# First and last (block, expert) pair with fixed weights; block 0 and b1 by one-hot products on TensorE

**Trace summary.** The page is one execution under the profiler, slowest core; times in us unless marked ns, Lnnn a source line. Parts: engine busy times, 40 slices in busy tenths (PEclk is TensorE's granted clock), DMA queues, the critical chain, the costliest instruction groups (busy, mean ns, idle before and its releaser), DMA issues.

```text
span 81.4 us, 2031 instructions
## 1 busy us (share of the span) xinstructions
PE 62.4 (77%) x694; PEld 44.4 (55%) x694; DVE 43.2 (53%) x157; ACT 33.4 (41%) x91; POOL 32.1 (39%) x53
## 2 busy tenths in 40 slices
PE   4969998840699778655327999999999999998400
PEld 2235544210448453312007888888999999997300
DVE  5237899999987867999703023433324222232100
ACT  4324795750002259800000553444555666665000
POOL 6206896519001458238778400000000165544630
PEclk9999999999857999999555559999999999999996
DMA  0999999000005131605987989978867798401100
GB/s 16 276 304 307 291 291 240 1 0 0 0 0 137 39 94 57 198 3 153 246 323 249 309 277 354 337 279 256 302 240 246 267 242 267 177 32 36 60 32 0
DMA packets 13689, 14.11 MB, mean 173 GB/s; under 512 B 984, under 2 KB 9456, under 8 KB 13680
## 3 DMA queue, kind: packets, MB, share of 16 engines
q1 hardware_dynamic: 12896, 12.29, 49.1%
q0 software_dynamic: 640, 1.57, 6.8%
q10 hardware_dynamic: 144, 0.13, 0.8%
HBM read 8.49 MB, written 1.57 MB: 124 GB/s over the span
## 4 chain that ended last, share of the span: by engine, by line
PE 48%; DVE 27%; DMA 6%; POOL 5%; issue 4%; DVEq 3%; SPq 2%; ACT 1%; ACTq 0%
PE ps L883 19%; PE ps L899 16%; DVE inv L495 8%; DMA x_sb<-in_x_dram 6%; PE ps L804 3%; PE ps L728 3%; DVEq L230 2%; DVE xn L482 2%; DVE stats L461 2%; DVE kf L490 2%; POOL mv L282 2%; PE ps L733 2%; PE ps L893 2%; PE ps L862 2%; POOL rstd L282 1%
## 5 line engine op out<-in xcount | busy, mean ns | idle before, releaser
L439 ACT ACTIVATE hid<-ps,pair_b 128x128 f32<-128x128 f32 x60 | 17.2, 369 | 23.5 <-PE ps L883 23.5
L883 PE MATMUL ps<-pair_sxT,w_sb 128*64 128x128 f32 x240 | 17.2, 293 | 0.6 <-DVE pair_sxT L699 0.6
L361 POOL DMA_INDIRECT out_dram<-acc,order x8 | 7.8, 972 | 24.1 <-DVE acc L707 24.1
L899 PE MATMUL ps<-w_sb,hid 128*64 128x128 f32 x240 | 16.5, 282 | 0.3 <-ACT hid L439 0.3
L733 PE MATMUL ps<-ones 128*128 128x512 bf16 x38 | 12.0, 438 | 5.1 <-DVE inv L495 2.7
L883 PEld LDWEIGHTS ps<-pair_sxT,w_sb 128*64 128x64 f32 x240 | 15.0, 150 | 0.9 <-DVE pair_sxT L699 0.9
L707 DVE SCALAR_TENSOR_TENSOR acc<-ps,share,acc 128x128 f32 x15 | 5.3, 351 | 16.5 <-PE ps L899 16.5
L899 PEld LDWEIGHTS ps<-w_sb,hid 128*64 128x64 f32 x240 | 13.6, 142 | 0.5 <-ACT hid L439 0.5
L355 POOL DMA_INDIRECT acc<-x_rows,order x8 | 7.9, 990 | 5.1 <-DVE order L633 2.9
L733 PEld LDWEIGHTS ps<-ones 128*128 128x128 bf16 x38 | 3.4, 106 | 9.6 <-DVE inv L495 3.2
L693 DVE COPY sxT<-ps 128x128 f32<-128x128 f32 x8 | 2.3, 291 | 8.3 <-PE ps L728 5.8
(11 more groups left out here) (131 smaller groups left out, 86.5 us busy)
## 6 DMA issues: line engine op xcount, KB each, us to landing
w_sb<-in_w_dram SPq DMA_DIRECT2D x15, 256.0 KB, 4.3
w_sb<-w_all SPq DMA_DIRECT2D x15, 256.0 KB, 4.4
w_all<-in_w_dram SPq DMA_DIRECT2D x4, 512.0 KB, 7.2
c_sb<-in_ctx_dram SPq DMA_DIRECT2D x2, 256.0 KB, 4.1
x_sb<-in_x_dram SPq DMA_DIRECT2D x2, 256.0 KB, 4.5
x_rows<-x SPq DMA_DIRECT2D x2, 256.0 KB, 2.5
x_rows<-xn SPq DMA_DIRECT2D x2, 256.0 KB, 2.3
vcr_sb<-in_vcr_params_dram SPq DMA_DIRECT2D x1, 212.5 KB, 4.9
```

Of the source, the lines that this page charges most:

```text
L361: pool.indirect_dma_start(out=out_rows, out_offset=bass.IndirectOffsetOnAxis(ap=order[:, b:b + 1].bitcast(U32), axis=0), in_=acc[:, b, 0:D ...
L439: last = act.activation(hid[:, i % HIDS, c, :], ps[i % HRING][:, c * P:(c + 1) * P], ACT.Gelu, bias=pair_b1[:, i, c:c + 1])
L883: mm = pe.matmul(ps[i % HRING][j * HALF:(j + 1) * HALF, c * P:(c + 1) * P], w1_sb[:, i, c * P + j * HALF:c * P + (j + 1) * HALF], pair_sxT ...
L899: mm = pe.matmul(to[j * HALF:(j + 1) * HALF, 0:D], hid[:, i % HIDS, c, j * HALF:(j + 1) * HALF], w2_sb[:, i, c, :], start=False, stop=(c = ...
```

**Starting point.**

- median of the timed runs: 82.93 us
- profiled execution: time / span: 83.24 us / 81.4 us
- PE, DVE, ACT, POOL busy: 62.4, 43.2, 33.4, 32.1 us
- mean granted TensorE clock: 0.907
- first weight fetch of a pair begins (L267): 36.53 us
- rows of the second block are turned (L728): 42.23 us
- weights of the third pair are fetched from (L267): 42.40 us
- first `hidden` (L883) begins: 43.29 us
- the chain of waits reaches the last scatter (L361): 77.01 us

**Computes.**

```python
x = x + tanh(g_xattn) * attention(ctx, ctx, layernorm(x))   # cumulative normalisation over the 16 heads
xn = layernorm(x)                                           # (1024, 128)
probs = softmax(xn @ Wr)                                    # Wr (128, 8)
e = argmax(probs); p_max = max(probs)
h = gelu(xn @ W1[e] + b1[e])                                # W1 (8, 128, 512), b1 (8, 512)
x = x + tanh(g_ffn) * p_max * (h @ W2[e] + b2[e])           # W2 (8, 512, 128)
```

**Change tried.**

- Pair 0 is always (block 0, expert 0) and pair 14 always (block 7, expert 7), so their W1 is loaded at the start and their W2 is read from the resident copy `w2_all`; the fetches by expert number are left for pairs 1 to 13. The wait of the fetches on gathered rows stands before pair 3 and is for blocks 1 and 2.
- Block 0's turned rows are made by 16 products of `xn2` with one-hot masks `first_slot` (`bring_first`) and copied by ScalarE; the gathers go in the order 1, 2, 3, 0, 4 to 7. The expert and block numbers are worked out before the slot masks.
- b1 of the pairs comes from one product with a one-hot mask (`b1_pick`) in place of three VectorE operations.
- The turns of blocks 1 to 7 are two products of 64 columns each. `keep_warm` issues 17 products in place of 4 ahead of the attention output, and 3 in place of 2 behind its first half. The splitting of b2 on GpSimd comes before the second `rstd`.

```diff
-    AHEAD = 6
+    AHEAD, WRING = 6, 8
     SXTS = 3
     HALF = P // 2
-    WARM, WARM_START = 4, 7
+    WARM, WARM_START = 17, 7
+    LAST = PAIRS - 1
     PARTS = 3
-    TURNED = 2
+    TURNED = 3
     B2_ROWS = 96
+    B1_ROWS = E * FC
...
+        first_slot = sb("first_slot", [P, NT, P])
...
+            sp.dma_start(w1_sb[:, 0, :], w1[0:1, :, :].rearrange("o d f -> d (o f)")).then_inc(w1_fixed_in, 16)
+            sp.dma_start(w1_sb[:, LAST, :], w1[E - 1:E, :, :].rearrange("o d f -> d (o f)")).then_inc(w1_fixed_in, 16)
...
-            for i in range(PAIRS):
+            for i in range(1, LAST):
                 e = expert_of(sp, i)
-                if i == 2:
-                    sp.wait_ge(rows_in[0], 16)
+                if i == 3:
                     sp.wait_ge(rows_in[1], 16)
+                    sp.wait_ge(rows_in[2], 16)
                 if i >= AHEAD:
                     sp.wait_ge(h_ps, i - AHEAD + 1)
-                sp.dma_start(w1_sb[:, i, :], w1[bass.ds(e, 1), :, :].rearrange("o d f -> d (o f)")).then_inc(w1_in[i], 16)
+                sp.dma_start(w1_sb[:, i, :], w1[bass.ds(e, 1), :, :].rearrange("o d f -> d (o f)")).then_inc(w1_in[i % WRING], 16)
...
+            pool.wait_ge(xb_done, NH)
             pool.wait_ge(b2_in, 16 * PARTS)
             pool.tensor_copy(b2_high[:], b2_sb[:]).then_inc(b2_high_done, 1)
...
             pool.wait_ge(b2_parts_done, PARTS)
+            for h in range(NH):
+                rstd(h, mv2[:, h * TH:(h + 1) * TH, 1], rstd2[:, h * TH:(h + 1) * TH], mv2_done, eps2_done, rstd2_done)
+
             pool.wait_ge(x1_written, 16 * NH)
             pool.wait_ge(xn2_written, 16 * NH)
             pool.wait_ge(order_done, 1)
-            for b in range(NT):
+
+            for b in (1, 2, 3, 0, 4, 5, 6, 7):
                 pool.indirect_dma_start(
...
+            act.wait_ge(b1T_ps, 1)
+            act.activation(b1T[:], ps[7][0:B1_ROWS, P:2 * P], ACT.Copy).then_inc(b1T_done, 1)
...
+            act.wait_ge(first_ps, 1)
+            act.activation(sxT[:, 0, :], ps[6][:, 0:P], ACT.Copy).then_inc(first_done, 1)
+            act.wait_ge(b1_ps, 1)
+            act.activation(pair_b1[:].rearrange("p i c -> p (i c)"), ps[4][:, 0:PAIRS * FC], ACT.Copy)\
+                .then_inc(pair_b1_done, 1)
             act.wait_ge(pair_b1_done, 1)
...
+            dve.wait_ge(past_made, 1)
+            dve.tensor_tensor(begun[:], pair_past[0:B2_ROWS, :, :],
+                              begin[0:B2_ROWS, :].unsqueeze(1).broadcast_to(pe_), ALU.is_gt).then_inc(begun_done, 1)
             dve.wait_ge(placed_done, 1)
             dve.reduce_sum(pos[:], placed[:], AX_X).then_inc(pos_done, 1)
+            dve.wait_ge(begun_done, 1)
+            dve.reduce_sum(begun_no[:], begun[:], AX_X).then_inc(begun_no_done, 1)
             dve.wait_ge(pos_done, 1)
...
+            pick = [B1_ROWS, PAIRS, FC]
+            dve.wait_ge(b1_expert_made, 1)
+            dve.wait_ge(chunk_made, 2)
+            dve.scalar_tensor_tensor(b1_pick[:], begun_no[0:B1_ROWS, :].unsqueeze(2).broadcast_to(pick), b1_expert[:],
+                                     b1_chunk[:].unsqueeze(1).broadcast_to(pick), ALU.is_equal, ALU.mult)\
+                .then_inc(b1_pick_done, 1)
             dve.wait_ge(order_ps, 1)
             dve.tensor_copy(order[:], ps[7][:, 0:NT]).then_inc(order_done, 1)
-            dve.wait_ge(begun_done, 1)
-            dve.reduce_sum(begun_no[:], begun[:], AX_X).then_inc(begun_no_done, 1)
-            dve.wait_ge(begun_no_done, 1)
-            dve.tensor_scalar(pair_expert[:], begun_no[0:1, :], 1.0, None, ALU.subtract).then_inc(expert_done, 1)
-
-            dve.scalar_tensor_tensor(pair_block[:], pair_no[0:1, :], 1.0, begun_no[0:1, :], ALU.add, ALU.subtract)\
-                .then_inc(block_done, 1)
+            for t in range(NT):
+                dve.tensor_scalar(first_slot[:, t, :], column_no[:], pos[:, t:t + 1], 0.0, ALU.add, ALU.is_equal)\
+                    .then_inc(first_slot_done, 1)
+            dve.wait_ge(block_done, 1)
+            blocks = [0, block_of_pair(dve, 1)]
...
-            dve.tensor_tensor(of_expert[:], begun_no[:].unsqueeze(2).broadcast_to(pe_),
-                              expert_no[:].unsqueeze(1).broadcast_to(pe_), ALU.is_equal).then_inc(of_expert_done, 1)
-            dve.wait_ge(of_expert_done, 1)
-            dve.tensor_tensor(b1_masked[:], of_expert[:].unsqueeze(2).broadcast_to([P, PAIRS, FC, E]),
-                              b1_sb.rearrange("p e c -> p c e").unsqueeze(1).broadcast_to([P, PAIRS, FC, E]),
-                              ALU.mult).then_inc(b1_masked_done, 1)
-            dve.wait_ge(b1_masked_done, 1)
-            dve.reduce_sum(pair_b1[:], b1_masked[:], AX_X).then_inc(pair_b1_done, 1)
+            def copy_sxt(b):
+                dve.wait_ge(sxT_ps, b)
+                dve.tensor_copy(sxT[:, b, :], ps[6 + b % 2][:, 0:P]).then_inc(sxT_done, 1)
+
+            def place_sxt(i, b):
+                if i > SXTS:
+                    dve.wait_ge(h_ps, i - SXTS + 1)
+                dve.wait_ge(first_done, 1)
+                dve.wait_ge(sxT_done, min(i, NT - 1))
+                dve.tensor_copy(pair_sxT[:, i % SXTS, :], sxT[:, bass.ds(b, 1), :].rearrange("p o s -> p (o s)"))\
+                    .then_inc(pair_sxT_done, 1)
+
+            def residual(i, b):
+                at = slice(b, b + 1) if i in (0, LAST) else bass.ds(b, 1)
+                here = acc[:, at, 0:D].rearrange("p o d -> p (o d)")
+                if i:
+                    dve.wait_ge(res_done, i)
+                else:
+                    dve.wait_ge(rows_in[0], 16)
+                dve.wait_ge(e_ps, i + 1)
+                dve.scalar_tensor_tensor(here, ps[HRING + i % ERING][:, 0:D], share[:, i:i + 1], here,
+                                         ALU.mult, ALU.add).then_inc(res_done, 1)
+
+            for i in range(1, TURNED):
+                copy_sxt(i)
+                place_sxt(i, blocks[i])
+                blocks.append(block_of_pair(dve, i + 1))
             dve.wait_ge(gates_ps, 1)
             dve.reduce_sum(slot_gate[:], ps[5][:, 0:PARTS * NT].rearrange("p (k b) -> p b k", k=PARTS), AX_X).then_inc(slot_gate_done, 1)
...
+            turn(ps[7][0:B1_ROWS, P:2 * P], vcr_sb[:, 3 * D + E + 1:]).then_inc(b1T_ps, 1)
...
-            keep_warm(2, 7)
+            keep_warm(3, 7)
...
+            def bring_first():
+                pe.wait_ge(xn2_done, NT)
+                for t in range(NT):
+                    pe.wait_ge(first_slot_done, t + 1)
+                    for j in range(2):
+                        mm = pe.matmul(ps[6][j * HALF:(j + 1) * HALF, 0:P], xn2[:, t, j * HALF:(j + 1) * HALF],
+                                       first_slot[:, t, :], start=(t == 0), stop=(t == NT - 1))
+                mm.then_inc(first_ps, 1)
...
             def turn_sx(b):
                 pe.wait_ge(rows_in[b], 16)
-                if b >= 2:
-                    pe.wait_ge(sxT_done, b - 1)
-                turn(ps[6 + b % 2][:, 0:P], acc[:, b, D:2 * D]).then_inc(sxT_ps, 1)
+                if b == 2:
+                    pe.wait_ge(first_done, 1)
+                if b > 2:
+                    pe.wait_ge(sxT_done, b - 2)
+                for j in range(2):
+                    mm = pe.matmul(ps[6 + b % 2][j * HALF:(j + 1) * HALF, 0:P],
+                                   acc[:, b, D + j * HALF:D + (j + 1) * HALF], ident[:], start=True, stop=True)
+                mm.then_inc(sxT_ps, 1)
             def hidden(i):
-                pe.wait_ge(pair_sxT_done, i + 1)
-                pe.wait_ge(w1_in[i], 16)
+                if i in (0, LAST):
+                    rows = sxT[:, NT - 1 if i else 0, :]
+                    if i:
+                        pe.wait_ge(sxT_done, NT - 1)
+                    else:
+                        pe.wait_ge(first_done, 1)
+                    pe.wait_ge(w1_fixed_in, 16 * 2)
+                else:
+                    rows = pair_sxT[:, i % SXTS, :]
+                    pe.wait_ge(pair_sxT_done, i)
+                    pe.wait_ge(w1_in[i % WRING], 16 * (i // WRING + 1) if i % WRING else 16)
                 for c in range(FC):
                     for j in range(2):
                         mm = pe.matmul(ps[i % HRING][j * HALF:(j + 1) * HALF, c * P:(c + 1) * P],
                                        w1_sb[:, i, c * P + j * HALF:c * P + (j + 1) * HALF],
-                                       pair_sxT[:, i % SXTS, :], start=True, stop=True)
+                                       rows, start=True, stop=True)
                 mm.then_inc(h_ps, 1)
             def result(i):
                 if i >= ERING:
                     pe.wait_ge(res_done, i - ERING + 1)
+                if i == 2:
+                    pe.wait_ge(pair_b1_done, 1)
+                if i == 3:
+                    pe.wait_ge(slot_gate_done, 1)
+                weights = w2_all[:, E - 1 if i else 0, :, :] if i in (0, LAST) else w2_sb[:, i, :, :]
```

(87 more changed lines are left out.)

7 lines of the change are left out of this document (1 added, 6 removed).

**Predicted.** VectorE's chain was taken to bound up to 35 us, then gathered rows, then TensorE from the first hidden product; 5.9 - 0.6 + 0.2 + 0.1 = 5.6 us off 82.9 gives 77.3 us, range 75.4 to 79.4.

**Outcome.** Faster: a run takes 5.4% less time than it did.

The changed kernel took 78.94 us (median of 4, 77.98 to 80.38) beside 83.09 us before (median of 4, 82.58 to 83.72): ratio 0.946, 95% interval 0.934 to 0.958. The profiled execution took 79.04 us with a span of 77.2 us, against 81.4 us before. Medians here are over all executions, while a ratio leaves out the executions more than 1.5% above the fastest of their kernel.

A forecast was written before the change was run, and what follows sets the result against it.

The forecast's parts named there:

- a shorter hole between the sorting and the pairs: Between the VectorE chain, up to 35 us, and TensorE's hidden products: the change was to act on the wait there.
- Block 0 without a gather: After the cast of order: 16 products replace block 0's gather, ending near 37.2 us; hidden 0 runs from 37.5 to 38.5.
- Behind that it waits for gathered rows: From 35 us to the first hidden product: the kernel before was said to wait for gathered rows; no size of its own.
- the first products of the pairs, 5.9 us of the sum: Pairs 0 to 2: hidden 1 at 41.0 and hidden 2 at 43.2 in place of 49.12, a gain of 5.9 us.
- The clock: First products: at half clock from 43 to 48 us before; hidden 0 was to keep it up; no gain of its own.
- Late weights for pair 3, 0.6 us: Pair 3: weights held back until block 2 is there come near 46, wanted at 45.4; 0.6 us given back.
- The front: Ahead of order: 17 warm products raise the clock for about 0.5 us, as VectorE binds; earlier block numbers take 0.4 back.
- the 0.1 us of the forecast: Ahead of order: the gain entered in the sum for warm products (about 0.5 us) against earlier block numbers (0.4 back).
- The tiled turns, 0.2 us: The rest of the pairs: the old pace, with 0.2 us less for the tiled turns.
- The forecast's other case, 83.5 us: Pairs 0 to 3: TensorE waits, half clock for three more pairs, about 1.9 us each, plus late weights: 83.5; slower 0.02.

**Why the prediction was right on direction and high on size.**

The prediction was 77.3 us (75.4 to 79.4), faster; 78.94 us was measured. The forecast gain was 5.6 us, the measured one 4.15. The main cause of the outcome is what it said, a shorter hole between the sorting and the pairs: the third hidden product follows the cast of the sorted order by 10.05 us in place of 14.18, which is 4.13 of the 4.2 us by which the profiled executions differ. What made that up is less simple than it said, and only in part shown: block 0's products make about 1 us of it, and the rest came with less VectorE work ahead of the first product, a new order of work on TensorE, a higher clock and earlier weight fetches together.

- **Block 0 without a gather: right in kind.** The first hidden product started at 38.72 us in place of 43.29. With block 0's rows gathered again and all else kept the kernel took 80.24 us, 1.3 more than the changed one, without an interval; 1.0 of it lies behind the cast of the order. So this part is about a quarter of the gain.
- **"Behind that it waits for gathered rows": only half of the wait.** In the kernel before, block 0's rows were turned at 39.70 us and copied only at 42.56: VectorE was first busy with the b1 work (37.5 to 39.4) and then with the loads of three block numbers (40.20 to 42.5), and the chain of waits goes through these. Block 1's rows came at 42.23. With block 0's rows still gathered and the rest of the change in place, the first hidden product followed the cast by 5.93 us in place of 8.35, and by 4.26 in the changed kernel. The prediction has no term for this work of VectorE behind the cast.
- **The step that was mis-sized: the first products of the pairs, 5.9 us of the sum, measured 4.6.** The prediction had block 0's 16 products end near 37.2, hidden 1 start at 41.0 and hidden 2 at 43.2; they came at 38.2, 42.28 and 44.51. It had the clock stay up there, but it had fallen to 0.50 at 35.5 us, and the 16 products took 3.22 us. That alone did not cost the time: with six more unused products around there the clock was at 1.00 and hidden 0 started at 37.55, as forecast, and hidden 1 came at 42.27 all the same, since block 1's rows, forecast for 39.7, were there only at 40.76. With the five unused products behind hidden 0 taken out, the rows were there by 39.80, and hidden 1 started at 42.20 behind the gelu of pair 0 (40.08 to 41.23) and result 0. The prediction added up one chain, where three end within about a microsecond: rows, gelu and clock.
- **The clock: named, not priced.** The prediction told of the half clock from 43 to 48 us and gave it no share of its own. Raised in the kernel before, by twelve unused products in the hole, it brought the third hidden 2.0 us forward, but the fourth only 0.5, since its W1 had been asked for at 44.22 us and took 6.48 us: 82.50 us, 0.6 to 0.8 gained, within the spread of the kernel before (80.79 to 85.08). With the wait of the fetches moved one pair on as well, cast to end fell by 1.65 us in place of 0.6 with the products alone; the wait moved alone gained nothing. So clock and fetches look like limits side by side, which one profiled execution each suggests and the times do not confirm (82.54 us against 83.69, not clear of noise).
- **Late weights for pair 3, 0.6 us: did not come.** Block 2's rows, forecast for about 42, had let them be asked for at 40.51 us, and the fourth hidden, at 46.85, had no wait for them. The margin is thin: with pair 0's weights fetched too, one execution waited 0.97 us there and 0.98 for the next.
- **The front: mis-sized.** The prediction gave the 17 warm products 0.5 us, took 0.4 back, and held that VectorE binds. With the old number of them the changed kernel took 80.29 us (78.39 to 80.75), and the profiled execution lost 1.8 us ahead of the cast and nothing behind it. From the second reciprocal of the attention to the second half of `x`, where the clock differs, five profiled kernels with 4 such products took 8.77 to 9.90 us and five with 17 took 8.39 to 8.50: 0.3 to 1.5 us, 1.0 on average. The kernel before shows 8.77 in its trace, the cheapest of its group, so the small gain of the front in these two traces (0.48 us at the cast) is partly the luck of that execution, and so is the nearness to the 0.1 us of the forecast.
- **The tiled turns, 0.2 us: not there.** A pair with a turn goes at 2.17 us in place of 2.19. In the chain of waits the turn is shorter (0.22 for 0.26) and so is the product of b2 (0.06 for 0.18), and the hidden product is longer (1.02 for 0.87); one pair, with a wait for its copied rows, took 2.55.
- **The forecast's other case, 83.5 us, was added up wrong:** three pairs at half clock, 1.9 us each, on top of 77.3, which holds the late weights already, make 83.0. It did not come: from 39 us on the clock was at 1.00.
- **What stays open.** The profiled executions differ by 3.72 us behind the cast (46.46 to 42.74). The kernels between them line up: 0.61 with the twelve products, 1.04 more with the fetches' wait moved, 1.10 more with all the rest of the change but block 0's products, 0.97 more with those. Each step is a difference of two single executions, and the kernel before with that wait alone moved came out 0.55 longer, so steps of this size are not certain, and what the 1.10 consists of is not shown; the shorter VectorE work and the new order on TensorE are in it. With pair 0's weights fetched again the kernel took 79.39 us, ratio 0.945 to the kernel before against 0.946, but the profiled one of its executions, which took 80.57, lost 1.9 us behind the cast in waits for weights; how often that comes is open. b1 by a product was not tried alone; in the changed kernel VectorE idles 3.3 us ahead of the first row copy, so the old 2.0 us of b1 work would have ended near 40.2, beside a first gelu that starts at 39.99: by this argument, and no run, putting it back alone would cost little there. In the kernel before it stood in the chain, with the loads behind it.

**What to carry to other kernels.**

When a stretch starts behind a hole, list every chain that ends at its first steps, with its end time, before adding up one: here taking 1.2 us out of one gained 0.3 to 0.4, twice, since others ended within a microsecond. A limit that gives nothing alone may give in company, so test two together before dropping either. And where the granted clock falls in one trace, look at several executions before pricing it, for the share it takes moves from one to the next.

**What the runs showed of the hardware.**

- In the kernel before, TensorE's granted clock fell to half (1.2 GHz) between 21 and 22 us, behind a stretch from 17.4 to 21.1 us in which only 4 products ran. In the five profiled kernels with 4 unused products there it was back near 25 us in two and near 27.5 in three, and the cast of the order came 1.2 to 1.5 us later in those three. With 17 products there the clock stayed at 1.00 from 20 to 30 us in all five. The Trainium skill's page "TensorE: Matmul & The Clock Gate", Part 1, puts it that the throttled state is the default and activity releases it; the traces agree.
- A W1 fetch of 256 KB took 4.3 us from issue to landing at the median in the kernel before, and 6.48 us when it was asked for among gathers and other fetches at a DMA share of 0.93. The first gathered rows were turned 3.7 us behind the start of their gather in the kernel before (36.01 to 39.70). In two variants of the changed kernel, with two pairs' weights asked for at the same distance around it, the turn came 4.9 us behind the start (35.88 to 40.76) in one and 3.9 (35.90 to 39.80) in the other; why these two differ is not shown. The Trainium skill's page "DMA: Bandwidth & Descriptors", in "Issuing engines are not separate DMA queues", says that transfers of all issuing engines run on the same 16 engines and interleave; the slow fetch fits that, and no run here takes it apart.
- Where GpSimd was splitting b2 at the same time, either VectorE's step or GpSimd's was slow. The product of attention on VectorE (L535, 128x512) took 0.86 us in the changed kernel, with GpSimd's subtraction beside it at its usual 0.42; with six more unused products it took 0.62, and that subtraction 0.99. GpSimd's copies of 32x128 grew from 0.28 to 0.63 us. VectorE lost 0.2 to 0.3 us in this stretch, the price of the moved b2 work.
